# Twelve tile slots in the memory of X instead of six of their own, and a group's row numbers read into registers at once

**Trace summary.** How to read it: one execution, slowest core, us unless ns; L and a number is a source line. 1 busy time by engine, 2 the same in 40 slices (tenths; PEclk the granted TensorE clock), 3 DMA queues, 4 the chain that set the end, 5 groups by cost and what they waited for, 6 DMA issues and landing times.

```text
span 614.4 us, 20156 instructions
## 1 busy us (share of the span) xinstructions
PE 482.3 (79%) x6634; PEld 390.7 (64%) x6635; DVE 496.6 (81%) x1235; ACT 337.3 (55%) x943; POOL 385.8 (63%) x701
## 2 busy tenths in 40 slices
PE   0038999989989989988988998952359798899882
PEld 0015777767767766766776776641129697888882
DVE  6455998898899899899889889859976768777771
ACT  0124555665675775775675675542217566666660
POOL 5004575677887887887788788775203555555554
PEclk9999999999999999999999999995558989999997
DMA  8922122213222222222322321010121212222220
GB/s 225 247 84 81 48 63 82 68 52 90 83 63 79 81 68 71 84 72 65 96 72 62 94 76 39 15 36 19 36 56 44 72 50 66 66 69 69 59 57 13
DMA packets 74078, 44.07 MB, mean 72 GB/s; under 512 B 6866, under 2 KB 71454, under 8 KB 74032
## 3 DMA queue, kind: packets, MB, share of 16 engines
q1 hardware_dynamic: 66240, 32.39, 19.3%
q0 software_dynamic: 4352, 8.53, 4.2%
q10 hardware_dynamic: 3440, 2.55, 1.5%
HBM read 34.32 MB, written 9.65 MB: 72 GB/s over the span
## 4 chain that ended last, share of the span: by engine, by line
DVE 34%; PE 33%; issue 14%; DMA 9%; SPq 5%; POOL 2%; DVEq 1%; ACT 1%; POOLq 0%; ACTq 0%
DVE mx L528 6%; PE PS L1033 6%; DVE sc L533 5%; PE PS L1041 4%; DVE rspread L538 4%; DMA out<-lent,tin 4%; PE PS L1049 4%; PE PS L1023 3%; PE PS L1017 3%; DMA tin<-rows 3%; PE PS L1057 3%; DMA X<-in_x 2%; PE PS L1081 2%; SPq L245 2%; SPq L280 2%
## 5 line engine op out<-in xcount | busy, mean ns | idle before, releaser
L844 ACT ACTIVATE shared<-PS 124x640 f32<-124x640 f32 x128 | 89.4, 698 | 85.7 <-PE PS L1033 85.1
L528 DVE TENSOR_REDUCE mx<-PS 128x8 f32<-128x616 f32 x128 | 101.6, 794 | 17.4 <-PE PS L1023 15.4
L352 POOL TENSOR_TENSOR vm<-lent,ownhead 124x192 f32<-124x192 f32 x128 | 73.1, 591 | 60.9 <-PE PS L1049 59.8
L533 DVE TENSOR_TENSOR sc<-PS,mx 128x616 f32<-128x616 f32 x128 | 102.0, 797 | 3.2
L1033 PE MATMUL PS<-ident,sc 128*124 128x128 f32 x640 | 96.6, 282 | 3.4 <-ACT shared L844 1.5
L450 POOL DMA_INDIRECT out<-lent,tin x72 | 74.0, 1028 | 30.4 <-issue 30.4
L1033 PEld LDWEIGHTS PS<-ident,sc 128*124 128x124 f32 x640 | 70.8, 141 | 19.1 <-issue 16.8
L398 POOL DMA_INDIRECT rows<-pay,pay_i x64 | 68.4, 1068 | 12.1 <-issue 11.4
L538 DVE RECIPROCAL rspread<-PS 128x128 f32<-128x128 f32 x64 | 60.8, 950 | 16.3 <-PE PS L1049 16.3
L1041 PE MATMUL PS<-shared,ownhead 124*32 124x128 f32 x1536 | 55.2, 276 | 16.8 <-DVE X L549 16.7
L364 POOL TENSOR_TENSOR kbd_hi<-kp_hi,rowsel 128x308 fp32r<-128x308 f32 x64 | 45.3, 707 | 22.9 <-DVE kp_lo L521 21.9
(11 more groups left out here) (192 smaller groups left out, 1102.2 us busy)
## 6 DMA issues: line engine op xcount, KB each, us to landing
lent<-in_ctx SPq DMA_DIRECT2D x64, 154.0 KB
tin<-rows SPq DMA_DIRECT2D x72, 66.0 KB, 1.8
X<-in_x SPq DMA_DIRECT2D x8, 512.0 KB, 9.5
ctxq<-in_ctx SPq DMA_DIRECT2D x16, 154.0 KB
lent<-in_ctx SPq DMA_DIRECT2D x16, 128.0 KB
lent<-in_ctx SPq DMA_DIRECT2D x16, 120.0 KB
lent<-in_ctx SPq DMA_DIRECT2D x16, 94.0 KB
lent<-in_ctx SPq DMA_DIRECT2D x16, 86.0 KB
```

The costliest lines, as they stand in the source:

```text
L352: ins = nc.gpsimd.tensor_tensor(vm[:, j % 2, v], ctxv[:, s, j, 2 * v:2 * v + CH].rearrange("r c (u v d) -> r c u v d", u=2, v=2)[:, :, :, ...
L528: nc.vector.tensor_reduce(mx[:, u], scores_of(u), AX.X, ALU.max).then_inc(mx_done, 1)
L533: nc.vector.tensor_tensor(sc[:, u, 0:2 * GK].rearrange("p (g i k) -> p g i k", g=2, k=SK), scores_of(u), mx[:, u].unsqueeze(3).broadcast_t ...
L844: nc.scalar.activation(PT[:, s, u, :], PS[0:CR, 4:6, :].rearrange("r v c -> r (v c)")[:, 0:CP * P], ACT.Exp, scale=float(1.0 / np.sqrt(HD) ...
```

**Starting point.**

- time, median of 3: 617.04 us (615.22 to 618.39)
- profiled execution: 616.48 us, its span 614.4 us
- PE busy: 482.3 us (79%)
- DVE busy: 496.6 us (81%)
- ACT busy: 337.3 us (55%)
- POOL busy: 385.8 us (63%)
- last stage: first tile load issued: 451.63 us
- last stage: first and last sum of a pair (L742): 466.87 and 602.83 us

**Reference program.**

```
x = x + tanh(g_xattn) * cross_attention(ctx_1024, layernorm(x), mask, Wq, Wk, Wv, Wo, bo)
x = x + tanh(g_ffn)   * moe(layernorm(x), ...)

moe(h):   # x is 64 x 128 tokens of 128 numbers; layernorm has gamma, beta
  shared_out = silu(h @ sw1.T) @ sw2.T                 # sw1 256 x 128, sw2 128 x 256, ternary x row scale
  probs = softmax(h @ router_w.T)                      # 8 experts
  top_prob, top_idx = max(probs), argmax(probs)
  routed_out = top_prob * (silu(h @ ew1[top_idx].T) @ ew2[top_idx].T)
  return shared_out + routed_out
```

**Patch.**

`tin` becomes a view of the first 3168 numbers of each partition of X, with twelve slots, and has no memory of its own. The 36 pairs run as three groups of twelve. In every group but the first, SyncE reads the 24 row numbers into registers ahead of the group's first wait; in the first it still reads each ahead of its load. The register reads of TensorE and ScalarE go by the group too, and so cover 24 tiles (28 on TensorE) instead of 12 (16). `res`, in the memory of `lent`, has twelve slots too.

```diff
-SLOTS = 6
+SLOTS = 12
 NG = NT // 2 // SLOTS
...
-        tin = sb("tin", [P, SLOTS, 2, ROW])
+        tin = X[:].rearrange("p b d -> p (b d)")[:, 0:SLOTS * 2 * ROW].rearrange("p (k a c) -> p k a c", k=SLOTS, a=2)
...
             def group(g, first=False):
+                rows = None if first else nc.values_load_multi_w_load_instructions(
+                    tile_row[0:1, bass.ds(g * 2 * SLOTS, 2 * SLOTS)], engines=[mybir.EngineType.SP], min_val=0, max_val=E * REGION,
+                    skip_runtime_bounds_check_because="tile_row is a sum of counts of 0 or more, kept to E * REGION by a minimum")[1]
                 for k in range(SLOTS):
                     if not first:
                         sp.wait_ge(out_done[k], 32 * g)
                     for a in range(2):
-                        row = sp.value_load(tile_row[0:1, bass.ds((g * SLOTS + k) * 2 + a, 1)], min_val=0, max_val=E * REGION)
+                        row = rows[2 * k + a] if rows else sp.value_load(tile_row[0:1, 2 * k + a:2 * k + a + 1], min_val=0, max_val=E * REGION)
                         sp.dma_start(tin[:, k, a, :], A["rows"][bass.ds(row, P), :]).then_inc(tile_in[k], 16)
```

**Effect.** Faster: a run takes 3.0% less time than it did.

The changed kernel takes 598.71 us (597.78 to 598.89, four runs) against 616.38 us in the runs beside it: ratio 0.9701, 95% interval 0.9672 to 0.9730.

A forecast was written before the change was run, and what follows sets the result against it. The prediction took the six-slot ring and TensorE to bound the last stage by turns. From 617.0 us it took 17.7 for TensorE's pace and added 2.0 for border reads, 601.3 us; it predicted 601.5, range 598.5 to 607.

The forecast's parts named there:

- The cause: Last stage, 36 pairs: six slots and TensorE bound it by turns; twelve slots leave TensorE's 3.38 us a pair.
- the give-back: At two group borders TensorE reads 28 registers instead of 16: an estimated 2 us lost.
- one flat pace: Last stage, first to last pair's sum: 35 steps of 3.38 us each, 118.3 us in all.
- the sum's first term: Last stage: 35 steps at TensorE's pace take 118.3 us instead of 135.96, 17.7 us less.
- The clock: Last stage: beyond 13.8 us idle, the 17.7 us saving is time at a granted clock under 1.00 behind long gaps.
- it might lag: Last stage: GpSimd needs about 3.2 us a pair, just under TensorE's pace, and may lag a little at the end.
- The strongest way to the other side: Ring time moves to scatters, register loads, code; two 9 us border stalls; 617 to 619 us; within 0.5% 0.03, slower 0.02.

**Why the prediction was right in its cause and short in its size.**

**The cause.** The prediction said that the ring of six slots and TensorE bound the last stage by turns, and that twelve slots would leave TensorE alone to set the pace. That held. The main cause of the gain is that the tile loads' ring went off the critical path. VectorE normalises two pairs ahead, so from a pair's sum over its scatter, the load into the freed slot and the normalisation to the next sum on that chain lie n - 3 pairs in a ring of n. By the pace, one such turn took 11.0 to 12.4 us in the mean in every kernel where the ring was short (5.52 us x 2 pairs in a ring of five; 3.68, 3.87, 4.03 and 4.14 us x 3 pairs in rings of six). The chains of waits bear the count out: before the change scatters stand on it at 481.83, 494.89 and 506.71 us, 13.1 and 11.8 us apart with three sums between, and with a ring of five eight turns of 10.9 us follow each other with two sums in each. TensorE needs 3.38 us a pair: three pairs are 10.1 us, less than a turn, and four are 13.5 us, more than a turn. The measured times jump just there: 667.7 us with five, 612.0 with six, 598.5 with seven, 598.7 with twelve, all with the same code otherwise, so neither the longer groups nor the tiles' place in X is the cause.

**The rival inside the change.** The kernel before had two cures in this change, and the prediction gave the whole gain to the slots without pricing the other. With twelve slots and the row numbers read one by one it took 598.70 us, so the slots alone carry all of the gain. But the row numbers read at once, put alone into the kernel before, took it from 618.7 to 607.0 us: 11.7 us. On a ring of six in groups of twelve they are worth 9.3 us (621.2 to 612.0). Each removes much of the same excess, the one by giving the turn four pairs or more of time, the other by making it shorter, so their gains don't add.

**The step that failed: the give-back, and one flat pace.** The prediction took 35 steps of 3.38 us, 17.7 us less than before, and then gave 2 us back for the longer register reads of TensorE at the two group borders (where one group of pairs ends and the next begins); in all 15.7 us. A step is the time from one pair's sum to the next. Measured were 17.7 us between the medians, 18.4 by the ratio, and 18.47 in the steps of the traces. That the first of these equals the 17.7 us of the sum's first term is chance: the short last steps (1.8 us) are offset by the borders (0.9 us) and by a start of the stage 0.92 us later. The two borders cost 0.40 and 0.48 us, 0.88 in all, and not 2. TensorE's own read of 28 row-of-expert registers lasts 1.8 to 2.0 us in its queue:
```profile
L1160 PEldq TENSOR_LOAD <-tile_e x3: 1804/1888/2032, 458.6 to 540.8; - x3
```
but its sequencer stands ahead of its matmuls, and only the last fifth to quarter surfaces as a hole. The last of the three reads begins at 540.8 us and so ends at about 542.7; the transposes, which would have started at about 542.4, start at 542.86 after 0.28 us idle, and the first of them is slower. The 3.3 us of issue gaps from which the prediction took its 2 us were another thing. They stand at the first layer (L1176 before the change) and not at the transposes behind the reads, and in each of the three places the matmul waits for VectorE:
```profile
508.43 0.82 PE L1176 MATMUL PS<-hpart,W1T 128*128 128x256 bf16 x6 [1.19 <-DVE hpart L731]
```
Those gaps were the short ring's own waits and went with the short ring. And the flat pace was too long for the last two steps, which are 3.16 and 1.81 us, 1.8 us less than two full ones: there is no further pair to work on in between. The kernel before had the same 3.17 and 1.81, so this could have been read ahead of the run:
```profile
597.85 0.42 DVE L742 TENSOR_TENSOR lent<-tin,PS 128x256 f32<-128x256 f32 x1 [0.87 <-PE PS L1199]
601.02 0.42 DVE L742 TENSOR_TENSOR lent<-tin,PS 128x256 f32<-128x256 f32 x1 [2.10 <-PE PS L1199]
602.83 0.42 DVE L742 TENSOR_TENSOR lent<-tin,PS 128x256 f32<-128x256 f32 x1 [0.74 <-PE PS L1199]
```
Together 1.12 + 1.79 us, against 0.1 us of steps rounded down: that is the 2.8 us by which the steps' 18.47 exceed 15.7. A start of the stage 0.92 us later, from attention code that had not changed, hid a part of it.

**The clock.** The prediction split its 17.7 us into 13.8 us of TensorE's idle time and the rest, 3.9 us, at a lower granted clock behind long holes. The traces bear the kind of it out, but not the size. With six slots one first layer's matmuls took 1.16 and 1.49 us instead of 0.82 and 0.83 right behind a hole at 488 to 491 us, with a clock of 0.98 over the stretch; with twelve it is 1.00 and no such matmul is left. From 480 to 590 us before the change the clock was 0.83 over 490 to 500 us and 1.00 in every other 10 us, which is worth about 1.7 us (an estimate, 0.17 x 10 us). TensorE's idle time between the first and the last sum fell from 13.85 to 0.52 us and its busy time from 122.11 to 116.97 us; the part of these 5.1 us that isn't the clock is not broken down.

**GpSimd.** The prediction feared that it might lag, at 3.2 us a pair. It didn't: it goes on waiting for VectorE's sums, and the tail behind the last sum is 11.6 us in both kernels.

**The strongest way to the other side** was that the ring's time would move to scatters, register reads and code at the borders. SyncE does wait 43.1 us for scatters still, but far ahead of need: the last tile is loaded 22 us before VectorE normalises it, against 2.8 us before the change.

**The fixed part of a turn.** Two transfers' latencies lie in each: at the median 1.8 to 1.9 us from a tile load's issue to its landing, and 2.3 us (2.5 in the changed kernel) for a scatter. The Trainium skill, "DMA: Bandwidth & Descriptors", section "Anatomy of one DMA", puts about 2.0 us of fixed time on a transfer that GpSimd issues, mostly the completion. The scatter's 2.3 us agree in size; by that rule fewer bytes would hardly make it shorter, and no run here moved fewer. The Trainium skill, on the same page, section "Rules for kernel authors", says to issue early and wait late, which is what the seventh slot does here: 612.0 us became 598.5.

**What to carry to other kernels.**

For a ring of buffers, work out the turn (last use, store landed, load issued and landed, first use) and how many items pass in it, which is the slots less the lead of the stages inside (three here); compare with the bottleneck engine's time for as many items. The effect is a step: here, with the row numbers read at once, one slot more than six was worth 13.4 us, and the five after it nothing. While a ring is just too short, every half microsecond of the issuing engine in it counts, a register read as well as a wait, and once it is long enough none of it does; so price such parts against each other, not one after the other. Count the first and last items of a pipeline by their own steps. And before a row of idle time is taken as the price of one thing, look at what the engine waits for in that place.

**What the runs showed of the hardware.**

Reading many registers from SBUF by one instruction is far cheaper by the piece. On SyncE (ns min/median/max):
```profile
L276 SPq TENSOR_LOAD <-tile_row x2: 1445/1478/1511, 480.0 to 512.6; - x2
...
L283 SPq TENSOR_LOAD <-tile_row x24: 264/268/282, 452.9 to 478.8; - x24
```
One register takes 268 ns, 24 take 1478 ns, 62 ns each. Around a single read there is more: in the kernel before, the chain puts 0.65 us from the first step of the read (508.95) to the first of the DMA's own (509.60).
```profile
508.95 0.06 SPq L280
...
509.05 0.27 SPq L280
509.34 0.15 SPq L280
...
509.60 0.04 SPq L281
```
The Trainium skill, "Runtime: NRT & Kernel Launch", section "Instruction fetch mechanics", puts about 200 ns on a register even in bulk. These reads from SBUF took 62 ns each in bulk, so for them the measured figure is the one to take.
